# A transformer layer on eight cores: raw products ahead of the first norm, another order of the first units, and moved small waits

## The diff under test

Units 0 and 1 are multiplied with x as it lands. Each result is then multiplied by 1/std of its token, and the unit's column sums times -mean/std are added (`raw_out`); the column sums come from a matmul of one column with ones. The sums over features of chunks 0 and 1 are taken with four blocks side by side in 32-column parts of the array, as those of chunks 2 and 3 were; the squares of chunk 1 go to ScalarE. The norm works on 2048 columns at a time, with 1/std and mean/std broadcast. Units 2, 3 and 4 are multiplied with chunk 0 first, then with chunk 1. The weight of unit 0 is loaded ahead of x, and units 3 and 4 ahead of chunk 2. Behind that, the buffers of the packed down weights lie elsewhere and the wait ahead of the load for m = 1 is gone, the additions of the gate and up products at m = 0 stand ahead of most of the unpacking for m = 1, and sums for the second norm are issued some steps later.

```diff
+    if w < 5:
+        return 4 + 3 * t + w - 2
     return 2 * w + t if w < 16 else 32 + 2 * (w - 24) + t
...
-        s_dst = [[at(f"dstg{k}_{i}", (160, 148)[k] + 5.5 * i, 22 * 128, U8) for i in range(2)] for k in range(2)]
+        s_dst = [[at(f"dstg{k}_{i}", 160 + 5.5 * k + 2.75 * i, 22 * 128, U8) for i in range(2)] for k in range(2)]
...
-                if m == 1:
-                    e.wait_ge(v_h, 4 * NPR)
...
+                if c < 2:
+                    e.scalar_tensor_tensor(out=s_nmr[:], in0=bk[6][:], scalar=-1.0 / H, in1=s_st[:],
+                                           op0=ALU.mult, op1=ALU.mult).then_inc(v_rr, 1)
...
+            def unit_sum(w):
+                e.wait_ge(t_wb, w + 1)
+                e.tensor_copy(out=s_wb[:, w:w + 1], in_=bk[1 + 2 * w][:, 0:1]).then_inc(v_wb, 1)
+
+            def raw_out(w, t):
+                k = qk_order(w, t)
+                bank = bk[(w % 2) * 2 + t]
+                e.wait_ge(t_qk, k + 1)
+                e.wait_ge(v_rr, k + t + 1)
+                e.wait_ge(v_wb, w + 1)
+                e.tensor_tensor(out=bank[:], in0=bank[:], in1=s_st[:], op=ALU.mult).then_inc(v_rr, 1)
+                e.wait_ge(v_rr, k + t + 2)
+                e.scalar_tensor_tensor(out=bank[:], in0=s_nmr[:], scalar=s_wb[:, w:w + 1], in1=bank[:],
+                                       op0=ALU.mult, op1=ALU.add).then_inc(v_rw, 1)
+
             def ln_norm(c):
-                for j in range(NHC + 1):
-                    if j < NHC:
-                        xc = s_x[c][:, j * 512:(j + 1) * 512]
-                        e.tensor_mul(out=xc, in0=xc, in1=s_rstd[c // 3][:]).then_inc(v_nm, 1)
-                    if j >= 1:
-                        xc = s_x[c][:, (j - 1) * 512:j * 512]
-                        e.wait_ge(v_nm, c * NHC + j)
-                        e.tensor_sub(out=xc, in0=xc, in1=s_mr[c // 3][:]).then_inc(v_xn, 1)
-
-            for c in range(2):
-                ln_squares(c)
-                ln_chain(c)
-                ln_norm(c)
+                rstd, mr = (b[:].unsqueeze(1).to_broadcast([128, 4, 512]) for b in (s_rstd[c // 3], s_mr[c // 3]))
+                if c < 2:
+                    e.wait_ge(t_qk, 2 * (c + 1))
+                for i in range(9):
+                    if i < 8:
+                        xc = s_x[c][:, i * 2048:(i + 1) * 2048].rearrange("p (j t) -> p j t", j=4)
+                        e.tensor_tensor(out=xc, in0=xc, in1=rstd, op=ALU.mult).then_inc(v_nm, 1)
+                    if i >= 1:
+                        xc = s_x[c][:, (i - 1) * 2048:i * 2048].rearrange("p (j t) -> p j t", j=4)
+                        e.wait_ge(v_nm, 8 * c + i)
+                        e.tensor_tensor(out=xc, in0=xc, in1=mr, op=ALU.subtract).then_inc(v_xn, 1)
+
+            ln_squares4(0)
+            split_sums(0)
+            unit_sum(0)
+            ln_chain(0)
+            raw_out(0, 0)
+            unit_sum(1)
+            raw_out(1, 0)
+            ln_norm(0)
+            split_sums(1)
+            ln_chain(1)
+            raw_out(0, 1)
+            raw_out(1, 1)
+            ln_norm(1)
...
-                if n == 56:
+                if n == 58:
...
+                if m == 0:
+                    make_a11(1)
+                    add_c11(0)
+                    add_c22(0)
+                    make_a12(1)
+                    make_a21(1)
+                    make_a22(1)
+                    make_s1(1)
+                    make_s3(1)
+                    make_s2(1)
+                    make_b(1)
+                    rstd(1)
+                    e.wait_ge(v_l2, 2)
+                    e.wait_ge(v_c, 2)
+                    by_rstd(s_s1[0], s_s1[0], 0)
+                    by_rstd(s_s4, s_s4, 1)
+                    e.wait_ge(t_p, pos("a5", 0))
+                    by_rstd(s_sg12, bk[0], 1)
+                    continue
-                if m == 0:
-                    rstd(1)
-                    e.wait_ge(v_l2, 2)
...
+            def ln_squares1():
+                for i in range(8):
+                    r = 8 + i
+                    if i % 2 == 0:
+                        e.wait_ge(ld_x[1][i // 2], 16)
+                    e.wait_ge(t_x4, r - 1)
+                    e.activation(out=s_x4[r % 2][:], in_=s_x[1][:, i * 2048:(i + 1) * 2048], func=AF.Square,
+                                 bias=0.0, scale=1.0).then_inc(a_x4, 1)
...
+                if w < 2:
+                    e.wait_ge(v_rw, qk_order(w, t) + 1)
...
             ln_root(0)
             qk_out(0, 0)
+            ln_squares1()
             qk_out(1, 0)
             ln_root(1)
             qk_out(0, 1)
             qk_out(1, 1)
-            for w in range(2, 16):
+            for t in range(2):
+                for w in range(2, 5):
+                    qk_out(w, t)
+            for w in range(5, 16):
...
+            def raw_part(w, t, i):
+                if t == 0 and i == 0:
+                    e.wait_ge(ld_w[w], 16)
+                e.wait_ge(ld_x[t][i], 16)
+                for j in range(8 * i, 8 * i + 8):
+                    u = s_w[w][:, j * 128:(j + 1) * 128]
+                    last = e.matmul(out=bk[2 * w + t][:], lhsT=u, rhs=s_x[t][:, j * 512:(j + 1) * 512],
+                                    start=(j == 0), stop=(j == NHC - 1))
+                    if j == NHC - 1:
+                        last.then_inc(t_qk, 1)
+                    if t == 0:
+                        last = e.matmul(out=bk[2 * w + 1][:, 0:1], lhsT=u, rhs=s_ones[:, 0:1],
+                                        start=(j == 0), stop=(j == NHC - 1))
+                        if j == NHC - 1:
+                            last.then_inc(t_wb, 1)
...
-                        e.wait_ge(v_xn, c * NHC + j + 1)
+                    if w in (2, 24) and j % 4 == 0:
+                        e.wait_ge(v_xn, 8 * c + j // 4 + 1)
...
-            ln_sums(0, 0, NHC)
-            qk_group(0, 0)
-            qk_group(1, 0)
-            ln_sums(1, 0, NHC)
-            qk_group(0, 1)
-            qk_group(1, 1)
-            for w in range(2, 16):
+            e.wait_ge(v_cst, 3)
+            for i in range(4):
+                raw_part(0, 0, i)
+                ln_sums4(0, 2 * i, 2 * i + 2)
+            ln_totals(0)
+            for i in range(4):
+                raw_part(1, 0, i)
+            e.wait_ge(v_wb, 2)
+            for i in range(4):
+                raw_part(0, 1, i)
+                raw_part(1, 1, i)
+                ln_sums4(1, 2 * i, 2 * i + 2)
+            ln_totals(1)
+            for t in range(2):
+                for w in range(2, 5):
+                    qk_group(w, t)
+            for w in range(5, 16):
...
-                if 43 <= n < 51:
-                    if n == 43:
+                if 46 <= n < 54:
+                    if n == 46:
                         e.wait_ge(a_l2, 1)
                         e.wait_ge(ld_grp, 32)
-                    group_sums(0, n - 43)
-                if n == 58:
+                    group_sums(0, n - 46)
+                if n == 61:
...
+            load_w(0)
             for i in range(4):
                 load_x(0, i)
-            load_w(0)
             load_w(1)
             for i in range(4):
                 load_x(1, i)
             load_w(2)
+            load_w(3)
+            load_w(4)
             load_x(2, 0)
             load_x(2, 1)
-            load_w(3)
-            load_x(2, 2)
-            load_w(4)
-            load_x(2, 3)
             load_w(5)
             load_w(6)
+            load_x(2, 2)
+            load_w(7)
+            load_x(2, 3)
+            load_w(8)
             load_x(3, 0)
-            load_w(7)
+            load_w(9)
             load_x(3, 1)
-            load_w(8)
+            load_w(10)
             load_x(3, 2)
-            load_w(9)
+            load_w(11)
             load_x(3, 3)
-            for w in range(10, 40):
+            for w in range(12, 40):
...
```

More of the change, by code:

```diff
@@ L136, in build_nc @@
         s_msk = const("msk_sb", 6, F32, 4)
+        s_wb = const("unit_sums", 2, F32, 4)
         org = 18048
@@ L144, in build_nc @@
                at("x2", 64, 32 * 512, BF16), at("x3", 96, 32 * 512, BF16)]
-        s_xsq = [at(f"xsq{i}", 128 + i, 512, BF16) for i in range(2)]
         s_mut = at("ln_mean", 128, 512, F32)
@@ L149, in build_nc @@
         s_o32 = at("ones_32nd", 12, 128, BF16)
+        s_nmr = at("ln_nmr", 14, 512, F32)
         s_rstd, s_mr = ([at(f"{n}{i}", 130 + k - 2 * i, 512, BF16) for i in range(2)]
@@ L225, in build_nc @@
         ld_w, t_vu = sems("ld_w", 3), sem("t_vu")
-        v_sq, t_s, a_ln, v_ln, v_nm, v_xn = (sem("v_sq"), sem("t_s"), sem("a_ln"), sem("v_ln"),
-                                             sem("v_nm"), sem("v_xn"))
+        t_s, a_ln, v_ln, v_nm, v_xn = sem("t_s"), sem("a_ln"), sem("v_ln"), sem("v_nm"), sem("v_xn")
+        a_x4, t_wb, v_wb, v_rr, v_rw = sem("a_x4"), sem("t_wb"), sem("v_wb"), sem("v_rr"), sem("v_rw")
         v_x4, t_x4, v_th = sem("v_x4"), sem("t_x4"), sem("v_th")
@@ L363, in prog_vector @@
```

(76 more changed lines are left out.)

## What the kernel has to compute

```python
def ln(x): return (x - mean(x)) / sqrt(var(x) + 1e-5)
def attn(x):
    q, k, v = split(x @ Wqkv + bqkv, 3)          # 4096 -> 3 * 1024
    return softmax(q @ k.T / 32) @ v @ Wo + bo
def ffn(x):                                      # W = (q - zero) * scale by groups of 128
    return (silu(x @ Wg.T) * (x @ Wu.T)) @ Wd.T  # 4096 -> 11008 -> 4096
x = x + attn(ln(x))
x = x + ffn(ln(x))
```

## Baseline

| | |
|---|---|
| time, median | 4217.7 us |
| the profiled execution: time, span | 4218.67 us, 4217.1 us |
| busy share of the span: TensorE, VectorE, ScalarE | 98%, 70%, 13% |
| granted TensorE clock, 20 to 40 us, 40 to 60, 60 to 80 | 0.91, 0.58, 0.74 |
| the same, 80 to 100, 100 to 120, 120 to 140, then to 500 | 0.95, 0.50, 0.87, 1.00 |
| TensorE busy in these windows of 20 us, from 20 to 140 | 14.59, 11.42, 18.61, 13.00, 15.97, 19.74 us |
| what the DMA engines moved, 20 to 80 us | 165 to 173 GB/s |
| one reciprocal of 128x512 in float32 on VectorE | 3.35 us |
| one VectorE operation on 128x512 in float32, PSUM operand | 0.69 us |

### One profiled run, no edit

One profiled execution on the slowest core, in us unless ns is written; L12 is line 12 of the kernel. 1 busy time (PEld: TensorE's weight loads), 2 busy tenths in 40 slices (PEclk: granted clock), 3 DMA queues, 4 the chain that ended last, 5 costly groups with the idle time before them and its releaser, 6 DMA issues.

```text
span 4217.1 us, 54225 instructions; the slowest of 8 cores (4204.1 to 4217.1 us)
## 1 busy us (share of the span) xinstructions
PE 4120.3 (98%) x19156; PEld 1845.9 (44%) x19156; DVE 2948.8 (70%) x3464; ACT 562.3 (13%) x954; POOL 288.1 (7%) x389
## 2 busy tenths in 40 slices
PE   6999999999999999999999999999999999999999
PEld 1444444433444444444444444444444444444444
DVE  6215003778888888888888888888866667676876
ACT  0000102231111111111111111111111111111111
POOL 0000000020000000000000000000000011011000
PEclk8999999999999999999999999999999999999999
DMA  8744445372333333333333333333366576677765
GB/s 136 121 79 72 79 75 95 111 232 68 93 90 97 103 101 93 90 95 95 91 92 91 103 102 97 90 90 96 94 180 157 121 184 152 164 159 143 198 155 116
DMA packets 139399, 485.24 MB, mean 115 GB/s; under 512 B 15712, under 2 KB 22144, under 8 KB 127360
## 3 DMA queue, kind: packets, MB, share of 16 engines
q0 software_dynamic: 56624, 240.18, 30.4%
q1 hardware_dynamic: 78480, 202.15, 15.0%
q10 hardware_dynamic: 4032, 39.45, 3.1%
HBM read 375.29 MB, written 173.54 MB: 130 GB/s over the span
## 4 chain that ended last, share of the span: by engine, by line
PE 93%; DVE 3%; DMA 2%; issue 1%; ACT 0%; SPq 0%; DVEq 0%; POOL 0%; ACTq 0%; POOLq 0%
PE bank L1412 49%; PE bank L1508 23%; PE bank L1213 8%; PE bank L1236 5%; PE bank L1418 2%; PE bank L1278 1%; PE bank L1386 1%; PE bank L1315 1%; DMA dstg<-dq 1%; DMA x<-xin 1%; PE bank L1515 1%; DVE r1c L590 0%; DVE t L581 0%; DMA xo<-xin 0%; PE bank L1167 0%
## 5 line engine op out<-in xcount | busy, mean ns | idle before, releaser
L1412 PE MATMUL bank<-t,wsl 128*128 128x512 bf16 x5504 | 1246.1, 379 | 9.2 <-DVE s L669 8.3
L1508 PE MATMUL bank<-op,dsl 128*128 128x512 bf16 x4816 | 1056.0, 380 | 18.4 <-DVE out L861 11.7
L1412 PE MATMUL bank<-b,wsl 128*128 128x512 bf16 x4128 | 919.4, 379 | 2.0 <-DVE wsl L505 1.1
L1412 PEld LDWEIGHTS bank<-t,wsl 128*128 128x128 bf16 x5504 | 538.9, 98 | 660.6 <-issue 13.1
L1508 PEld LDWEIGHTS bank<-op,dsl 128*128 128x128 bf16 x4816 | 471.7, 98 | 591.3 <-issue 27.2
L1412 PEld LDWEIGHTS bank<-b,wsl 128*128 128x128 bf16 x4128 | 403.7, 98 | 490.3 <-issue 4.1
L505 DVE SCALAR_TENSOR_TENSOR wsl<-stg,sz 128x2048 bf16<-128x2048 uint8 x258 | 582.4, 2285 | 0.2 <-issue 0.2
L1213 PE MATMUL bank<-x,w_bf 128*128 128x512 bf16 x1536 | 359.1, 390 | 21.7 <-DVE x L424 16.6
L708 DVE SCALAR_TENSOR_TENSOR dsl<-dstg,ds 128x1408 bf16<-128x1408 uint8 (+2 forms) x240 | 297.2, 1271 | 17.0 <-DMA dstg<-dq 17.0
L1115 ACT ACTIVATE out<-bank 128x512 f32<-128x512 f32 x256 | 152.8, 597 | 940.0 <-PE bank L1508 884.5
L1213 PEld LDWEIGHTS bank<-x,w_bf 128*128 128x128 bf16 x1536 | 150.7, 99 | 228.9 <-issue 58.9
(11 more groups left out here) (174 smaller groups left out, 3052.1 us busy)
## 6 DMA issues: line engine op xcount, KB each, us to landing
stg<-guq SPq DMA_DIRECT2D x172, 512.0 KB, 4.5
y<-out POOLq DMA_DIRECT2D x128, 512.0 KB, 6.3
op_scr<-hao POOLq DMA_DIRECT2D x43, 1024.0 KB, 9.7
hs_scr<-hao POOLq DMA_DIRECT2D x84, 512.0 KB, 6.4
w_bf<-wqkv POOLq DMA_DIRECT2D x40, 1024.0 KB, 10.6
dstg<-dq SPq DMA_DIRECT2D x96, 352.0 KB, 5.1
op<-op_scr ACTq DMA_DIRECT2D x21, 1408.0 KB, 9.7
sz<-gusz SPq DMA_DIRECT2D x86, 256.0 KB, 2.6
```

What stands on the lines that cost most here:

```text
L1412: last = e.matmul(out=bank[:], lhsT=wslot(m, u)[:, j * 128:(j + 1) * 128], rhs=b[:, j * 512:(j + 1) * 512], start=(start and j == 0), stop ...
L1508: last = e.matmul(out=bank[:], lhsT=dslot(m, u)[:, j * 128:(j + 1) * 128], rhs=b[:, j * 512:(j + 1) * 512], start=(start and j == 0), stop ...
```

## A guess before measuring

TensorE was taken to bound the kernel, at 98% of the span. The start (34 to 39 us) and small waits (15 to 22 us) summed to about -53 us, taken as -50: 4168 us, range 4152 to 4190.

## Measured

The kernel now needs 1.3% less time.

The changed kernel takes 0.9868 of the time before, 95% interval 0.9854 to 0.9882: about 4162 us from 4217.7. Runs in which one die's clock was lowered stretched part of both sides (medians of all six runs: 4381.3 us, before 4261.9), so the ratio and all that follows rest on undisturbed ones, which took 4164.9 to 4166.6 us, 51 us less than before by the medians. The profiled execution took 4164.9 us, its span is 4163.4 (core 4), 53.7 under the 4217.1 before.

A forecast was written before the change was run, and what follows sets the result against it.

The forecast's parts named there:

- The start: Ahead of the first value product, mostly before 130 us: unit 5 begins at 133 to 138 us, saving 34 to 39 us.
- Products ahead of the norm: At the start: 64 steps beside nothing, unit 1 on chunk 0 to about 57 us, chunk 1 to about 77.
- Three units beside the second norm: Before unit 5: three units on chunk 0 cover 85 to 106 us; the second norm runs 98 to 118.
- the end of the second norm: On chunk 1: totals at 85 us, chain some 12 us, norm 98 to 118, unit 2 done near 119.
- allowance of up to 5 us for a half clock: Behind unit 2 on chunk 1: unit 5 begins at 133 to 138 us, part of a half-clock stretch counted in.
- small waits: TensorE's waits at the first gate tile, down products and root, with lower clock behind such gaps: 15 to 22 us won.
- nothing was seen to collide with the moved work: At the small waits: none of the moved work collides with work on TensorE's path; no size given.
- At the first gate tile: TensorE's wait for the sum there: most of 8.3 us won.
- At the root: TensorE's wait for the root: 3.7 us won.
- At the down products: TensorE's wait where the down products begin: most of 5.8 us won.
- the wait of 11.7 us for VectorE's additions (`out`): Placed where the down products begin: most of 11.7 us won.
- The other side: First norm with broadcast operands at the float32 rate, 2.8 us an operation, ends near 160 us; total 4222 us.

## Afterwards

### Why the total was right and its terms were not

The forecast was 4168 us, a gain of 50 us in 4218; by the ratio of the times it is 56, with 54 between the two profiled spans. The direction and the main mechanism hold. The two terms of the sum were each off, and that the errors cancelled was luck. The start (all ahead of the first value product) was put at 34 to 39 us and gave 45. The waits behind it were put at 15 to 22 us and gave 6 (by the ratios), 8 (by the spans) or 14 (by the stages of the eight cores).

**The main cause** of the gain is the start: the first value product begins 45.3 us earlier (334.3 to 289.0 us, medians of eight cores), because TensorE no longer stands still or follows block by block behind the layer norm of the first two chunks of x. With everything behind the start put back, the first value product still began at 289.5 us, and the kernel took 0.9882 of the time before (0.9858 to 0.9906). In the trace of before, TensorE waited 16.6 us for the two chains, each with its first normed block, and then stepped by 0.67 us through unit 0, from 47.0 to 67.1 us and from 101.7 to 121.8, where 0.2175 is its step at the full clock:

```profile
101.72 0.59 PE bank L1213
102.39 0.59 PE bank L1213
103.06 0.58 PE bank L1213
```

Twice 30 such steps are 27 us over the full rate (an estimate from these rows), so with the 16.6 us some 44 us were lost there.

**Products ahead of the norm.** It was said that units 0 and 1 on unnormed x give TensorE work while the sums, the root and the norm run. With these products put behind the norm again, and the rest kept, the first value product came 24.5 us later, and TensorE was busy 5.1 us between 40 and 60 us, not 16.3. Of the two parts that were taken away this is the larger.

**Three units beside the second norm.** It was said that units 2 to 4 on chunk 0 cover the chain and most of the norm of chunk 1. With the three multiplied one by one with both chunks, TensorE waited 10.2 us for normed blocks, and the first value product came 15.2 us later (11.7 to 18.9 on the four cores whose clock can be compared). The two parts don't add up to shares of 45.3, since each was taken away with the other kept in some form.

**What is left of the start.** Without the products ahead of the norm the first value product was still 20.8 us earlier than before. What is left to explain this is the three-unit order, sums by four blocks side by side, a wider norm and another order of loads. These were not taken apart. The trace of before shows what the sums can give: its full-width sums of chunk 1 hold TensorE from 76.3 to 93.4 us, while 16 of the packed ones add 1 us between two units (14.90 against 13.92 us).

**Why the start was undersized.** The step that failed is the end of the second norm (that of chunk 1). The totals were put at 85 us and the norm at 98 to 118, with 16 operations at their full 1.22 us. The totals were ready at 82.7 us, the chain behind them took 10.6 us, and the norm ran from 93.3 to 111.6:

```profile
103.56 1.22 DVE x L429
104.78 0.06 DVE x L433
104.84 1.00 issue
105.83 1.22 DVE x L429
```

```profile
109.24 2.35 DVE L433 TENSOR_TENSOR x<-x,ln_mr 128x2048 bf16<-128x2048 bf16 x2
```

The first four rows are from the chain, the last is from the timeline and holds the last two subtractions, which end at 111.59. A multiplication and a subtraction follow the pair before by 2.27 us, not 2.44: consecutive operations overlap a little, which a mean duration doesn't show. So the totals were 2.3 us early, the chain 2.4 us shorter and the norm 1.7, and unit 2 on chunk 1 was done at 112.4 us, not 119. The rest is the allowance of up to 5 us for a half clock behind that, which wasn't needed: the granted clock was 1.00 from 100 to 120 us (0.50 before, where each matmul waited for its normed block and TensorE did 28 in 20 us). Unit 5 began at 126.4 us, where 133 to 138 was forecast.

**Why the small waits were oversized.** The step that failed is that a removed wait was counted as won, and that nothing was seen to collide with the moved work. At the first gate tile 8.3 us of waiting went, and the stage from there to the down products became 3.9 us shorter (2168.2 to 2164.3 us; 3.6 to 5.7 on every core). Two waits are new there, 2.8 us for a ScalarE copy and 1.8 for the weights of the zero points, and 8.3 less 4.6 is 3.7. At the root a wait of 3.7 us went, and the waits for another ScalarE result grew from 5.4 to 6.4 us. The 1.5 us won between output product and gate and up products are not shown to come from the later sums: the cores differ by more.

At the down products 5.8 us for unpacked weights went, and on the core shown 6.7 us for operands came. Over the eight cores the waits for operands grew from 2.7 to 5.0 us in the median. Both kernels have the DMA engines 98% to 100% busy there. With 6 of 11 blocks of the first operands left out, no operand was waited for at the start of the down products, the clock stayed at 1.00, and that stage took 9.5 us less on the slowest core than in the changed kernel (8.0 less than in a kernel with the same down products on the same chip). So the transfers were the next limit at that point. In the median of the cores this stage still fell by 7.9 us, on the slowest of each kernel by 0.9; the time is that of the slowest.

The forecast also placed the wait of 11.7 us for VectorE's additions (`out`) wrongly. Only 2.9 of it stood where the down products begin. The longest, 6.2 us, came some 565 us later, where a load of packed weights took 26.6 us, and it hardly changed: 5.9 us of it stand in the changed kernel, and 8.4 of the 11.7 in all.

**The other side.** The forecast named a norm with broadcast operands at the float32 rate, 2.8 us an operation, as the way to 4222 us. It ran at 1216 ns. The Trainium skill's page "VectorE: DVE Perf Modes", in "The perf-mode tier table", gives a two-source operation on 2048 bf16 elements in SBUF 1224 ns. The trace agrees, and shows that repeating one operand over four blocks leaves the rate as it is.

### What to carry to other kernels

A linear product needn't wait for a norm of its input: multiply the raw input and put scale and shift on the result, and fill what is still uncovered with work on data that is already normed, in the order that covers it. Price a removed wait only after looking at what arrives next at that point, above all how busy the DMA engines are there, and read it on all cores, as the slowest sets the time. A sum that comes out right is no proof of its terms: mark the stages of both traces and check each.

### What the runs showed of the hardware

A matmul of one column of ones with its own 128x128 weight load cost next to nothing beside one of 512 columns. In the changed kernel's chain the pair steps by 0.24 us where the granted clock is 1.00 (52 to 57 us), and by 0.45 where it is 0.50 (49 to 51 us):

```profile
51.27 0.45 PE bank L1253
51.72 0.32 PE bank L1253
52.05 0.24 PE bank L1253
52.28 0.24 PE bank L1253
```

Without the small one a step is 0.217 us (13.92 us for 64), so it adds about 0.02 us, while the profile shows 181 ns as the mean duration of one. The Trainium skill's page "TensorE: Matmul & The Clock Gate", in "Back-to-back issue gap", puts the isolated gap of 512 columns at about 216 ns, which the 0.217 us match, and a sustained one at about 131 ns, which no stretch of these traces shows: 64 matmuls in a row take 13.92 us.

Waits were often paid in clock too. The granted clock of a core was low in stretches in which TensorE waited for the norm block by block (0.50 in 100 to 120 us of the kernel before, with 28 matmuls) or stood still in part (0.83 in 3070 to 3090 us of the changed kernel), and was 1.00 at the same place once it was kept busy. A standstill doesn't always show in it at once: with the products behind the norm TensorE was busy for 5.1 us from 40 to 60 us at a granted clock of 1.00, and the clock was 0.50 only from 80 to 84 us.
